# A decoder layer on one core: four stages in one block, with shared PSUM banks and waits in place of barriers

**Profiler page.** One profiled execution on the slowest core, in us unless ns is written; L12 is line 12 of the kernel. 1 busy time (PEld: TensorE's weight loads), 2 busy tenths in 40 slices (PEclk: granted clock), 3 DMA queues, 4 the chain that ended last, 5 costly groups with the idle time before them and its releaser, 6 DMA issues. The chain is left out here.

```text
span 1533.4 us, 24319 instructions
## 1 busy us (share of the span) xinstructions
PE 1507.2 (98%) x8336; PEld 1104.0 (72%) x8336; DVE 670.0 (44%) x1435; ACT 663.8 (43%) x1367; POOL 350.6 (23%) x250
## 2 busy tenths in 40 slices
PE   7999999999999999999999999999999999999998
PEld 5788888888887788888788885544468854444786
DVE  5777777767774638722133564311210042121012
ACT  5677777777885333223235432311123322111332
POOL 4455455454662333444100000000000000000000
PEclk9999999999999999999999999999999999999999
DMA  8456465464763423233233331222222214222122
GB/s 265 132 144 167 107 159 147 127 176 107 179 187 132 157 83 96 83 124 95 76 97 89 90 90 56 83 68 82 70 67 76 89 55 142 77 80 85 50 74 96
DMA packets 67511, 167.12 MB, mean 109 GB/s; under 512 B 9968, under 2 KB 9968, under 8 KB 67440
## 3 DMA queue, kind: packets, MB, share of 16 engines
q1 hardware_dynamic: 67440, 166.18, 37.1%
HBM read 124.19 MB, written 8.39 MB: 86 GB/s over the span
## 5 line engine op out<-in xcount | busy, mean ns | idle before, releaser
L1688 PE MATMUL f_bank<-x2t_hi,gu 128*128 128x512 f16 x896 | 339.6, 379 | 1.1 <-PEq L1234 1.1
L1688 PE MATMUL f_bank<-x2t_lo,gu 128*128 128x512 f16 x896 | 339.6, 379 | 0.0
L610 PE MATMUL proj<-t_hi,w_hi 128*128 128x512 f32 x432 | 185.4, 429 | 8.1 <-DVE t_lo L485 8.1
L610 PE MATMUL proj<-t_lo,w_hi 128*128 128x512 f32 x432 | 171.2, 396 | 0.0
L610 PE MATMUL proj<-t_hi,w_lo 128*128 128x512 f32 x432 | 170.7, 395 | 0.0
L286 POOL TENSOR_TENSOR w_lo<-w_raw,w_hi 128x1024 fp32r<-128x1024 f32 x53 | 127.8, 2412 | 169.8 <-ACT w_hi L341 169.8
L1688 PEld LDWEIGHTS f_bank<-x2t_hi,gu 128*128 128x128 f16 x896 | 87.7, 98 | 106.8 <-issue 1.8
L1688 PEld LDWEIGHTS f_bank<-x2t_lo,gu 128*128 128x128 f16 x896 | 87.7, 98 | 105.1
L1731 PE MATMUL f_bank<-wd,h_hi 128*128 128x512 f32 x416 | 162.2, 390 | 0.0
L1731 PE MATMUL f_bank<-wd,h_lo 128*128 128x512 f32 x416 | 161.9, 389 | 0.0
L1598 DVE SCALAR_TENSOR_TENSOR gated<-f_bank,gated 128x512 f32<-128x512 f32 x56 | 38.7, 692 | 246.3 <-PE f_bank L1688 246.3
(11 more groups left out here) (150 smaller groups left out, 2534.8 us busy)
## 6 DMA issues: line engine op xcount, KB each, us to landing
stack<-qk SPq DMA_DIRECT2D x256, 128.0 KB, 2.4
gu<-in_gate_up SPq DMA_DIRECT2D x56, 512.0 KB, 3.5
w_raw<-in_wqkv SPq DMA_DIRECT2D x48, 512.0 KB, 4.8
dw_raw<-in_dense SPq DMA_DIRECT2D x42, 512.0 KB, 3.5
ctx_raw<-in_ctx SPq DMA_DIRECT2D x64, 256.0 KB, 2.7
wd_raw<-in_down SPq DMA_DIRECT2D x56, 256.0 KB, 2.6
x_raw<-in_x_t SPq DMA_DIRECT2D x16, 256.0 KB, 4.0
att_t_scratch<-att_t SPq DMA_DIRECT2D x16, 256.0 KB, 5.0
```

Source lines behind the costliest of these rows:

```text
L610: last = nc.tensor.matmul(proj[(par + kind) % 2][:, :], w_half[a][:, kind, c, :], x_half[b][:, batch, c, :], start=(n % (3 * C) == 0), sto ...
L1688: last = nc.tensor.matmul(bank[:, :], gu[:, p, g, c, :], x2t_half[half][:, b, c, :], start=(c == 0 and half == HI), stop=(c == C - 1 and h ...
```

**Old kernel.**

- time, median of 3: 1536.17 us (1536.12 to 1537.32)
- span of the profiled execution: 1533.4 us
- TensorE busy (PE): 1507.2 us, 98% of the span
- VectorE busy (DVE): 670.0 us, 44%
- ScalarE busy (ACT): 663.8 us, 43%
- GpSimd busy (POOL): 350.6 us, 23%
- first matmul of `dense`, `cross`, `ffn`: 496.21, 747.46, 933.64 us

**Computes.**

```python
def attn(x):       # 32 heads of 32, ALiBi and causal mask
    qkv = einsum('bsd,od->bso', x, w_qkv) + b_qkv
    q, k, v = split(qkv)
    attn = softmax(mask(q @ k.T * hd ** -0.5 + alibi))
    return einsum('bsd,od->bso', attn @ v, w_out) + b_out

def xattn(text, features):
    Q = einsum('btx,dx->btd', text, Wq) + bq
    K = einsum('bpx,dx->bpd', features, Wk) + bk
    return softmax(Q @ K.T / 32) @ features

def ffn(x):        # 1024 -> 3584 -> 1024
    return (silu(x @ W_gate.T) * (x @ W_up.T)) @ W_down.T

x = layernorm(x + attn(x))
x = layernorm(x + xattn(x, ctx))
x = layernorm(x + ffn(x))
```

**Modification.** The four functions no longer open blocks. Each returns its five engine programs, and `decoder_layer` opens one block in which each engine runs its four programs in turn. The eight PSUM banks are taken once and handed to the stages; `cross` and `ffn` get them rotated by four. Where a stage's opening instruction needs data or a bank of the stage ahead, it waits on a semaphore of that stage. The diff below leaves out the lines that only move in indentation, and the `wait` lines are the only new instructions.

```diff
-def attention(nc, sem, place, at, at_rest, consts, qkv_bias, x_half, dense_fetch, dram):
+def attention(nc, sem, banks, place, at, at_rest, consts, qkv_bias, x_half, dense_fetch, dram):
...
-    with ExitStack() as scope:
-        def bank(name):
-            return scope.enter_context(nc.psum_tensor(name, [P, BANK], fp32))
-        proj = [bank("proj0"), bank("proj1")]
-        score = [bank("score0"), bank("score1"), None]
-        flip = [bank("flip0"), bank("flip1"), None]
-        o_ps = bank("o_ps")
-        misc = bank("misc")
-        block = scope.enter_context(nc.Block())
-        @block.sync
-        def _(sp):
+    proj = [banks[0], banks[1]]
+    score = [banks[2], banks[3], None]
+    flip = [banks[4], banks[5], None]
+    o_ps = banks[6]
+    misc = banks[7]
+    def sync(sp):
...
-    return y_early
+    return y_early, Programs(sync, gpsimd, scalar, vector, tensor)
...
 def dense(...)
-        acc = [bank("acc0"), bank("acc1")]
-        y_ps = bank("y_ps")
-        x1_ps = [bank("x1_ps0"), bank("x1_ps1")]
-        shift_ps = [y_ps, bank("shift_ps")]
-        block = scope.enter_context(nc.Block())
+    acc = [banks[2], banks[3]]
+    y_ps = banks[4]
+    x1_ps = [banks[6], banks[7]]
+    shift_ps = [banks[0], banks[1]]
...
             for n in range(AR, C):
                 load_a(n)
+        sp.wait_ge(early_done, EARLY)
             fetch.load_resid(sp, 1)
...
             def flip_y(w, p):
                 early = isinstance(w, int) and w < EARLY
-                if not early:
+            if early:
+                pe.wait_ge(early_done, w + 1)
+            else:
                     pe.wait_ge(y_done, w - EARLY + 1)
...
+    return Programs(sync, gpsimd, scalar, vector, tensor), out_done, shift_done
...
 def cross(...)
-    with ExitStack() as scope:
-        banks = [scope.enter_context(nc.psum_tensor(f"c_bank{k}", [P, BANK], fp32)) for k in range(8)]
-        block = scope.enter_context(nc.Block())
...
+            if phase in (0, 2):
+                pe.wait_ge(keys_done, (3 + phase // 2) * C)
+            if phase == 1:
+                pe.wait_ge(shift_done, B)
                 if phase in (2, 3):
                     pe.wait_ge(s_out, (phase - 1) * TB)
...
 def ffn(...)
-    with ExitStack() as scope:
-        banks = [scope.enter_context(nc.psum_tensor(f"f_bank{k}", [P, BANK], fp32)) for k in range(8)]
-        block = scope.enter_context(nc.Block())
...
+        dve.wait_ge(av_out, HALVES * B * TB)
             nc.vector.memset(eps[:, :], EPS).then_inc(eps_done, 1)
...
+        pe.wait_ge(first_x2_done, C)
             for b in range(B):
                 if b == 1:
...
 def decoder_layer(...)
+        banks = [semaphores.enter_context(nc.psum_tensor(f"bank{k}", [P, BANK], fp32)) for k in range(8)]
...
+        turned = banks[4:] + banks[:4]
...
+        block = semaphores.enter_context(nc.Block())
+        @block.sync
+        def _(sp):
+            attending.sync(sp)
+            densing.sync(sp)
+            crossing.sync(sp)
+            feeding.sync(sp)
...
+        @block.tensor
+        def _(pe):
+            attending.tensor(pe)
+            densing.tensor(pe)
+            crossing.tensor(pe)
+            feeding.tensor(pe)
```

More of the change, by code:

```diff
@@ L23 @@
 from contextlib import ExitStack
+import collections
 B, T, D = 2, 512, 1024
@@ L64, with idle @@
 MASKED = -3e38
+Programs = collections.namedtuple("Programs", "sync gpsimd scalar vector tensor")
+def idle(engine):
+    pass
 def wait(engine, semaphore, count):
@@ L803, in dense @@
     vectors_in = fetch.vectors_in
+    early_done = fetch.early_done
     resid_in = fetch.resid_in
@@ new lines, in dense, with resid_cols, at_block, sync @@
+    acc = [banks[2], banks[3]]
+    y_ps = banks[4]
+    x1_ps = [banks[6], banks[7]]
+    shift_ps = [banks[0], banks[1]]
+    def resid_cols(n):
+        return bass.ds(n * P, P) if not isinstance(n, int) else slice(n * P, n * P + P)
+    def at_block(n):
+        return bass.ds(n, 1) if not isinstance(n, int) else slice(n, n + 1)
+    def sync(sp):
+        def load_w(w, slot, source):
+            sp.wait_ge(w_done, w - EARLY - 1)
+            sp.dma_start(w_raw[:, slot, :, :].rearrange("p c n -> p (c n)"),
+                         dram["dense"][at_block(source), :, :].rearrange("a p n -> p (a n)")).then_inc(w_in[slot], 16)
+        def load_a(n):
+            sp.wait_ge(a_done, n - AR + 1)
+            sp.dma_start(a_raw[:, n % AR, :], dram["att_t"][C + n, :, :]).then_inc(a_in[n % AR], 16)
+        load_w(C, 0, 0)
+        load_w(C + 1, 1, 1)
+        sp.wait_ge(fetch.att_stored, 16 * UNITS)
+        for n in range(AR, C):
+            load_a(n)
+        sp.wait_ge(early_done, EARLY)
+        fetch.load_resid(sp, 1)
+        for q in range(1, 3 * B):
+            if q == 3 * B - 1:
+                sp.wait_ge(a_done, C)
+                context_fetch.start(sp)
+            with sp.Fori(1 if q == 1 else 0, C // 2) as i:
+                for p in range(2):
+                    load_w(i * 2 + (q * C + p), p, i * 2 + (q // B * C + p))
@@ new lines, in tensor, with products, flip_y, flip_x1 @@
+    def tensor(pe):
+        def products(q, n, p, first, end):
+            kind, b, w = q // B, q % B, n + q * C
+            moving = t1_half if kind == QUERY else t0_half
+            if first == 0:
+                pe.wait_ge(w_done, w - EARLY + 1)
+                if kind == OUT or (isinstance(n, int) and n < 2 and q <= B):
+                    wait(pe, y_done, w - EARLY - 1)
+                else:
+                    wait(pe, out_done, w - (B * C + 1))
+            for c in range(first, end):
+                if q == 1 and isinstance(n, int) and n == 0:
+                    pe.wait_ge(a_done, c + 1)
+                if kind == QUERY and isinstance(n, int) and n == 0:
+                    pe.wait_ge(x1_t_done, b * C + c + 1)
+                for k, (s, m) in enumerate(PAIRS):
+                    last = nc.tensor.matmul(acc[p][:, :], w_half[s][:, p, c, :], moving[m][:, b, c, :],
+                                            start=(c == 0 and k == 0), stop=(c == C - 1 and k == 2))
+            if end == C:
+                last.then_inc(block_done, 1)
+        def flip_y(w, p):
+            early = isinstance(w, int) and w < EARLY
+            if early:
+                pe.wait_ge(early_done, w + 1)
+            else:
+                pe.wait_ge(y_done, w - EARLY + 1)
+            wait(pe, y_added, w)
+            for t in range(TB):
+                source = y_early[:, w, P * t:P * t + P] if early else y_t[:, p, P * t:P * t + P]
+                last = nc.tensor.transpose(y_ps[:, P * t:P * t + P], source, ident)
+            last.then_inc(y_flipped, 1)
+        def flip_x1(b, c):
+            if c == 0:
+                pe.wait_ge(x1_done, (b + 1) * TB)
+            wait(pe, x1_t_done, b * C + c - 1)
+            for t in range(TB):
+                last = nc.tensor.transpose(x1_ps[c % 2][:, P * t:P * t + P],
+                                           resid[:, b * TB + t, P * c:P * c + P], ident)
+            last.then_inc(x1_flipped, 1)
+        def sum_dot(b):
+            pe.wait_ge(dot_done, (b + 1) * C)
+            for t in range(TB):
+                last = nc.tensor.matmul(shift_ps[b][:, t:t + 1], dot[:, b, P * t:P * t + P],
+                                        ones[:, 0:1], start=True, stop=True)
+            last.then_inc(shift_ps_done, 1)
+        def one_block(q, n, p, flips):
+            products(q, n, p, 0, C // 2)
+            if flips:
+                flip_y(n + (q * C - 1), 1 - p)
+            products(q, n, p, C // 2, C)
+        def block_between_flips(q, n, flips):
+            for k, (first, end) in enumerate(((0, 3), (3, 6), (6, C))):
+                products(q, n, n % 2, first, end)
+                if k < len(flips):
+                    flip_y(flips[k], flips[k] % 2)
+        block_between_flips(0, C - 2, (0, 1, 2))
+        block_between_flips(0, C - 1, (3, 4, 5))
+        block_between_flips(1, 0, (6, 7))
+        one_block(1, 1, 1, True)
+        with pe.Fori(1, C // 4) as i:
+            for p in range(2):
+                one_block(1, i * 2 + p, p, True)
+        for n in range(C // 2, C):
+            one_block(1, n, n % 2, True)
+            flip_x1(0, 2 * (n - 4))
+            flip_x1(0, 2 * (n - 4) + 1)
+        for n in range(C):
+            one_block(2, n, n % 2, n == 0)
+            if n >= 4:
+                flip_x1(1, 2 * (n - 4))
+                flip_x1(1, 2 * (n - 4) + 1)
+        one_block(3, 0, 0, False)
+        one_block(3, 1, 1, False)
+        with pe.Fori(1, C // 2) as i:
+            for p in range(2):
+                one_block(3, i * 2 + p, p, False)
+        for q in (4, 5):
+            pe.wait_ge(out_done, (q - 3) * C)
+            with pe.Fori(0, C // 2) as i:
+                for p in range(2):
+                    one_block(q, i * 2 + p, p, False)
+            if q == 4:
+                sum_dot(0)
+        sum_dot(1)
@@ L1180, in cross @@
```

(176 more changed lines are left out.)

1884 lines of the change are left out of this document (811 added, 1073 removed).

**Estimate beforehand.** TensorE, busy 98% of the span, sets the end. Gains of 1.7 (cross), 1.3 (feed-forward) and 0.35 us (dense) sum to 3.3 us, so 1536.2 - 3.3 = 1532.9 us, between 1531.8 and 1534.3.

**Effect.** Change in run time: -0.28%.

| | before | after |
|---|---|---|
| median time | 1536.84 us (10 runs, 1536.12 to 1537.93) | 1531.80 us (10 runs, 1529.79 to 1533.96) |
| ratio | | 0.9972, 95% interval 0.9964 to 0.998 |
| profiled execution: time, span | span 1533.4 us | 1529.79 us, span 1528.0 us |

The ratio is a gain of 4.3 us, with 3.1 to 5.5 as its interval (1536.84 times one minus the ratio); the medians alone differ by 5.0 us. Both profiled executions are quicker than their medians. That of after is the quickest of its ten (1529.79 us, 2.0 us under the median, with a span 1.8 us shorter than its time); the span of before, 1533.4 us, is one of about 1535.2 us by the same 1.8 us (an estimate), 1.6 us under its median. The spans differ by 5.4 us, more than the 4.3 us of the ratio.

What follows compares the result with a forecast made beforehand.

Steps and rivals of the forecast that it cites:

- Join to cross: Before cross attention: TensorE's stop of 1.7 us goes, as context chunks and the first batch's keys are ready early.
- the overlap of matmuls: At each stop: matmuls last 0.39 us but start 0.23 us apart, so a vanished stop gives about 0.16 us more.
- Join to the feed-forward stage: Before the feed-forward stage: inputs and banks are ready and VectorE has slack, so 1.13 + 0.16 = 1.3 us is gained.
- Join to dense: Before dense: TensorE starts about 1.2 us sooner, but only 0.3 to 0.4 stays; the rest becomes waiting for VectorE's addition.
- VectorE's lateness: At dense's second transpose of y: TensorE already waited 1.79 us for VectorE, which first splits four chunks that ScalarE delivers.
- The start and the tail stay as they are: At the kernel's beginning and end: no change claimed, so no gain or loss entered the sum.

**Why the prediction was right, and where its terms were off.**

The change puts four stages into one block without barriers. The prediction was a gain of 3.3 us to 1532.9 us, with a range from 1531.8 to 1534.3. The measured median is 1531.80 us, at the lower edge; the ratio's gain of 4.3 us has an interval from 3.1 to 5.5, which holds 3.3. With a half-width of 1.2 us, that the median fell just inside the range and not just outside it is luck.

**The main cause of the outcome is that TensorE, busy 98% of the time, no longer stands still at the entries to cross and to the feed-forward stage.** Matmul start to matmul start, the entry to cross fell from 2.84 to 1.03 us and the other from 1.51 to 0.23 us, 3.1 us in all. With the barrier put back ahead of dense alone, the kernel still took 1533.34 us, 3.4 us under before.

**Join to cross, predicted 1.7 us: right.** The traces give 1.81. The prediction took the idle time alone here and left out the 0.16 us that it adds to the other two for the overlap of matmuls; with it the term would have been 1.8 to 1.9. The semaphore waits put there (on the keys of the first batch) show no idle time of TensorE. With this join alone the kernel took 1534.95 us, 1.1 us under before, with an interval that holds 1.7.

**Join to the feed-forward stage, predicted 1.3 us: right.** The traces give 1.28: one idle time of 1.13 us and the overlap of successive matmuls, which a stop also destroys. No kernel had this join alone merged; with both this one and the join to cross merged the gain was 3.4 us. Whoever adds up idle times alone is short by that overlap.

**Join to dense, predicted 1.2 us gained at the barrier and all but 0.3 to 0.4 handed back: right in the net, with another path behind it.** With this join alone merged, the entry gave 0.89 us, as the first weights' split was 0.15 us late, and the wait for VectorE's addition of y grew from 1.79 to 2.30 us. The net is 0.4 us. The barrier was not what TensorE waited for there, only what it waited for first. The prediction laid VectorE's lateness to the four chunks that ScalarE delivers ahead of the addition. The rows show more: the first of these four splits takes 2.54 us and the others 0.68; a weight split of GpSimd had started 0.4 us ahead of it, and it is held as in the case told below. All eight profiled executions have this, at 2.53 to 2.56 us. The 1.86 us more are about as long as the wait itself (1.79 us before, 2.32 after), and by an estimate from these durations most of the wait would go with them. GpSimd's start hangs on ScalarE's weight split, and so it moved up by 0.4 us with it, as the chunks would have; that the net came out right is in part luck. Neither another order of GpSimd and VectorE at this place nor VectorE's additions between its splits was tried.

**The step that failed: "The start and the tail stay as they are", and with it the sum as a complete one.** The tail stayed (0.01 us), but the two profiled executions differ in two more places that the sum had no term for:

- 1.5 us in the opening of dense. VectorE's sixth split of the attention output took 2.89 us before, behind a GpSimd split that had started 0.13 us earlier, and 0.68 us after, ahead of it; TensorE's second wait for the addition, 1.28 us, went with it. All eight profiled executions, of these two kernels and six relatives, follow this. In four GpSimd started first, and the fifth or sixth split of VectorE, whichever was behind it, took 2.16 to 2.92 us and ended 0.54 to 0.56 us behind GpSimd's; in four VectorE's sixth split started first, and it took 0.68 or 0.69 us. At the full clock, dense was 246.95 to 247.50 us long where VectorE came first and 248.41 to 249.08 where GpSimd did. The Trainium skill, SBUF — State Buffer, section "SBUF: two separate sides", says that a VectorE operation with two SBUF inputs and a GpSimd operation that reads SBUF take one port pair for a whole instruction, whichever starts first. The trace agrees, 2.89 against 0.68 us, and so does the addition of 0.68 us that ran during GpSimd's work with PSUM as one input.
- 0.55 us within attention, whose code and order did not change. Its length over the eight profiled executions, 486.7 to 489.5 us, varies by more than that, and so does that of the four without a stretch at the lower clock (486.73 to 487.37). I count it as variation between executions.

Is the first of these a gain of the change? That is not shown. In the traces the order goes with when a transfer lands. GpSimd's weight split needs ScalarE's, and ScalarE makes that one behind its split of the sixth chunk of the attention output, for which it stood idle until the chunk had landed in seven of the eight executions. ScalarE's split of this chunk began 1.8 to 3.0 us ahead of VectorE's fifth split in the four executions where GpSimd came first, and from 1.3 us ahead to 0.1 us behind in the four where VectorE did. This is read off the eight traces and was not tested, and whether the change moves the landing is open. Of five profiled executions in which the order was left free, two had VectorE ahead: the changed kernel, and a kernel with the barrier ahead of dense. Three kernels had a wait put in to force the order, one way or the other, and in none of their profiled executions was it the wait that decided. With GpSimd made to wait for VectorE the kernel before took 1535.85 us, 0.9 us less with no change inside the interval, and the changed kernel 1531.83 us, the same as without; with VectorE made later the changed kernel took 1534.00 us. What remains between the 3.5 us that the three joins explain in the traces (0.4, 1.8 and 1.3) and the measured 4.3 us is 0.8 us, less than the half-width of the interval, and I leave it open. A part of it may be the slow clock behind a stop, told below: with the barrier at cross two of three profiled executions had it there, without it none of five. Whether this shows in the medians was asked with the cross join alone merged, and the 1.1 us measured do not speak for it.

The profiled execution also misled on the size: its span fell by 5.4 us, which holds 1.5 us and 0.55 us that are not the barriers'.

**What to carry to other kernels.**

Price the removal of a barrier per join, by the bottleneck engine's start-to-start distance across it, and then look one wait further: an engine let go sooner gains only up to its next wait, which here took back half a microsecond of 0.9. Before reading a small difference off two profiles, compare stretches that the change does not touch: here they moved by 0.5 us, and a neighbouring order of two engines by 1.5 us. Where VectorE and GpSimd both read SBUF near the critical path, look at who starts first: a start 0.13 us too late made a split 2.2 us longer. Whether a semaphore that fixes the order pays is not shown; with one neither kernel's median moved clear of noise. And before a trace is taken as proof of what an added wait does, look at what released the instruction behind it.

To see what sets the length of a stop at a barrier, look for the engine that finishes last: in the kernel before TensorE started 0.3 us behind the last instruction of any engine, and the longest of the three stops, 1.66 us, was the one ahead of which ScalarE finished late.

**What the runs showed of the hardware.**

A stop of TensorE of 1.7 to 2.0 us is followed, in some executions and not in others, by about 3 us at the lower clock (granted 0.50, 1.2 GHz), with matmuls of 0.63 us in place of 0.39. It was seen behind the wait of 2.0 us at 54 us of attention in four of eight profiled executions, behind the stop at cross in two of three, and behind the wait for the addition in one of eight, where that wait was 1.9 us; it was not seen behind any of the four that were 2.3 us long. In the execution where only cross had it, that stretch cost 1.60 us (186.27 against 184.67 us from the first to the last matmul of cross). So a stop can cost twice what its idle time says, though not each time. The Trainium skill, TensorE: Matmul & The Clock Gate, section "What's actually happening", tells of a clock gate that follows how busy TensorE has lately been; the trace agrees in that between the first 13 us and the last matmuls the granted clock fell from 1.00 to 0.50 only behind such stops. Why it did so behind some of them and not behind others is open.
